# Maxima of two heads in one score product, with Q turned in pairs of heads and the second heads moved by transfers

## What was changed

Q's columns are laid without zeros, two heads to a block of 32 rows, so two transposes turn a batch, and ScalarE copies half as much, into the even places of `QT`. The keys are laid three times: as before with the row of ones, and twice more, once in rows 0 to 15 and once in rows 16 to 31 with zeros elsewhere, so that one product of 256 columns gives the scores of both heads for their maxima. The odd heads are brought to rows 0 to 15 of the odd places of `QT`, which the exponentials need, by four transfers per batch (`shift`); the maxima of a batch are sent after these have landed (`shifted`), since they overwrite row 16. In periods 0 to 2 searches of the weights' maxima, the load of two scales and the transfers of batch 0 are put elsewhere.

```diff
-        KT = sb("KT", [128, NB, S], f32)
+        KT = sb("KT", [128, NB, 3, S], f32)
-        Q = sb("Q", [S, RING, HG, G, 32], f32)
+        Q = sb("Q", [S, RING, HG // 2, G, 32], f32)
...
-        SEARCH = {1: [(0, 0), (0, 1), (0, 2)], 2: [(0, 3), (1, 0), (1, 1)], 3: [(1, 2), (1, 3)]}
+        SEARCH = {2: [(0, 0), (0, 1), (0, 2), (0, 3), (1, 0), (1, 1)], 3: [(1, 2), (1, 3)]}
...
+            def shift(b, groups=range(G)):
+                r = b % RING
+                if b == 0:
+                    sp.wait_ge(pads_ready, 1)
+                sp.wait_ge(qts_done, b + 1)
+                for g in groups:
+                    sp.dma_start(QT[32 * g:32 * g + HD, r, 1::2, :], QT[32 * g + HD:32 * g + 32, r, 0::2, :]).then_inc(shifted[r], 16)
...
             load_k(1)
+            shift(0, range(2))
             load_x(3)
             load_v(0)
...
                 sp.wait_ge(nmt_done, b + 1)
+                sp.wait_ge(shifted[r], rows_in(b))
-                for q in range(2 if b == 0 else 4):
+                for q in range(3 if b == 0 else 4):
...
             for p in range(NB):
                 maxima(p)
                 loads(p)
+                if there(p + 1):
+                    shift(p + 1)
...
-            vec.memset(Q[:, :, :, :, HD:], 0.0).then_inc(pads_ready, 1)
+            vec.memset(QT[:, :, 1::2, :], 0.0).then_inc(pads_ready, 1)
...
                 row_max(p, 0)
+                if p == 2:
+                    for w, c in SEARCH[p][:3]:
+                        abs_max(w, c)
...
-                for w, c in SEARCH.get(p, ()):
+                for w, c in SEARCH.get(p, ())[3 if p == 2 else 0:]:
...
-                sc.copy(QT[:, b % RING, :, :], P_QT[:, :].rearrange("p (h s) -> p h s", h=HG)).then_inc(qts_done, 1)
+                sc.copy(QT[:, b % RING, 0::2, :], P_QT[:, 0:2 * S].rearrange("p (j s) -> p j s", j=HG // 2)).then_inc(qts_done, 1)
+            def first_shift():
+                act.wait_ge(pads_ready, 1)
+                act.wait_ge(qts_done, 1)
+                for g in range(2, G):
+                    act.dma_start(QT[32 * g:32 * g + HD, 0, 1::2, :], QT[32 * g + HD:32 * g + 32, 0, 0::2, :]).then_inc(shifted[0], 16)
...
-                for q in range(2, 4):
-                    act.dma_start(QT[HD::32, 0, :, 32 * q:32 * q + 32], NMT[32 * q:32 * q + G * HG, 0, :]).then_inc(nm_row[0], 16)
+                act.wait_ge(shifted[0], rows_in(0))
+                act.dma_start(QT[HD::32, 0, :, 96:128], NMT[96:96 + G * HG, 0, :]).then_inc(nm_row[0], 16)
...
             q_out(0)
+            first_shift()
...
                 if p == 0:
                     first_maxima()
-                    load_scales()
...
+                if p == 1:
+                    load_scales()
...
-                for hh in range(HG):
-                    last = tr(P_QT[:, hh * S:(hh + 1) * S], Q[:, b % RING, hh, :, :].rearrange("p g d -> p (g d)"), IDF[:, :])
+                for j in range(HG // 2):
+                    last = tr(P_QT[:, j * S:(j + 1) * S], Q[:, b % RING, j, :, :].rearrange("p g e -> p (g e)"), IDF[:, :])
...
-            def s_max(b, g, hh):
+            def s_max(b, g, j):
-                return mm(P_S[:, g, hh * S:(hh + 1) * S], QT[rows, b % RING, hh, :], KT[rows, b, :],
+                return mm(P_S[:, g, 2 * j * S:2 * (j + 1) * S], QT[rows, b % RING, 2 * j, :],
+                          KT[rows, b, 1:3, :].rearrange("p h t -> p (h t)"),
                           start=True, stop=True, tile_position=(32 * g, 0))
...
-                return mm(P_S[:, g, :], KT[rows, b, :], QT[rows, b % RING, :, :].rearrange("p h s -> p (h s)"),
+                return mm(P_S[:, g, :], KT[rows, b, 0, :], QT[rows, b % RING, :, :].rearrange("p h s -> p (h s)"),
...
-            pe.wait_ge(pads_ready, 1)
...
-    kt = _np.zeros((4, 32, B, T), ctx.dtype)
-    kt[:, 0:16] = ctx.reshape(B, T, 4, 16).transpose(2, 3, 0, 1)
-    kt[:, 16] = 1.0
+    kt = _np.zeros((4, 32, B, 3, T), ctx.dtype)
+    kt[:, 0:16, :, 0] = kt[:, 0:16, :, 1] = kt[:, 16:32, :, 2] = ctx.reshape(B, T, 4, 16).transpose(2, 3, 0, 1)
+    kt[:, 16, :, 0] = 1.0
```

More of the change, by code:

```diff
@@ L129, in chunk @@
             return next(c for c, (i, j) in enumerate(chunks) if i <= b < j)
+        shifted = [sem(f"shifted{i}") for i in range(RING)]
         x_in = [sem(f"x_in{c}") for c in range(len(CX))]
@@ L218, in heads @@
             if t is Q:
-                return Q[:, b % RING, :, :, 0:HD]
-            return X[:, b, :].rearrange("p (g h d) -> p h g d", g=G, h=HG)
+                return Q[:, b % RING, :, :, :]
+            return X[:, b, :].rearrange("p (g j e) -> p j g e", g=G, j=HG // 2)
         def there(b):
@@ L242, in load_k @@
                 a, b = CK[c]
-                sp.dma_start(KT[:, a:b, :], kt[:, a:b, :]).then_inc(kt_in[c], 16)
+                sp.dma_start(KT[:, a:b, :, :], kt[:, a:b, :, :]).then_inc(kt_in[c], 16)
             def load_v(c):
@@ L796, in maxima @@
                     wait(pe, pr_done, 2 * (p - 2) + j)
-                    for hh in range(HG):
+                    for pair in range(HG // 2):
                         for g in (2 * j, 2 * j + 1):
-                            last = s_max(p, g, hh)
+                            last = s_max(p, g, pair)
                     last.then_inc(smax_done, 1)
@@ L1024 @@
         'x': _np.asarray(inputs['x']).transpose(1, 0, 2),
-        'kt': kt.reshape(128, B, T),
+        'kt': kt.reshape(128, B, 3, T),
         'v1': v1,
```

## What the kernel has to compute

```python
q, k, v = layernorm(x), ctx, ctx
scores = einsum("bghsd,bgtd->bghst", qh, kh) * 0.25
out = einsum("bghst,bgtd->bghsd", softmax(scores, -1), vh)
x = x + out.reshape(b, s, 256) @ Wc.T + bc
xq = fake_quant(layernorm(x), s1, -8, 7)
h = relu(xq @ fake_quant(W1).T + b1q)
out = x + fake_quant(h, s2, 0, 15) @ fake_quant(W2).T + b2q
```

## Baseline

| what | value |
|---|---|
| median of 3 runs | 144.38 us |
| the profiled execution: own time, span | 144.39 us, 142.5 us |
| TensorE matmul, VectorE busy | 126.4 us (89%), 113.5 us (80%) |
| ScalarE, GpSimd busy | 89.0 us (62%), 85.1 us (60%) |
| from 20 to 40 us: TensorE, VectorE | 16.16 of 20 us, 18.81 of 20 us |
| from 52.5 to 100 us: TensorE, VectorE | 45.30 of 47.5 us, 42.70 of 47.5 us |
| from 0 to 10, 10 to 20, 20 to 30 us: share of the transfer engines | 0.72, 0.70, 0.42 |
| granted TensorE clock from 10 to 20 us, elsewhere to 130 us | 0.83, 1.00 |

### One profiled run, no edit

How to read it: one execution, slowest core, us unless ns; L and a number is a source line. 1 busy time by engine, 2 the same in 40 slices (tenths; PEclk the granted TensorE clock), 3 DMA queues, 4 the chain that set the end, 5 groups by cost and what they waited for, 6 DMA issues and landing times.

```text
span 142.5 us, 3476 instructions
## 1 busy us (share of the span) xinstructions
PE 126.4 (89%) x1180; PEld 79.8 (56%) x1188; DVE 113.5 (80%) x233; ACT 89.0 (62%) x151; POOL 85.1 (60%) x189
## 2 busy tenths in 40 slices
PE   7995989977788899999996999999999999879981
PEld 2473564545455575657465684847544444567750
DVE  4499569998989899798899897999998658754452
ACT  4132775938585889876793465665768574368650
POOL 3571699789896789888888464252628253660000
PEclk9999689999999999999999999999999999999999
DMA  3983795240004000000000011010100101112222
GB/s 106 285 288 104 223 373 188 32 137 24 2 1 138 17 0 7 1 1 2 5 1 1 9 37 34 12 39 0 39 7 4 37 0 37 41 37 74 78 71 74
DMA packets 7927, 9.14 MB, mean 64 GB/s; under 512 B 3171, under 2 KB 5862, under 8 KB 7910
## 3 DMA queue, kind: packets, MB, share of 16 engines
q1 hardware_dynamic: 5560, 6.55, 14.8%
q10 hardware_dynamic: 2350, 2.37, 5.3%
HBM read 6.69 MB, written 2.10 MB: 62 GB/s over the span
## 4 chain that ended last, share of the span: by engine, by line
PE 49%; DVE 26%; issue 8%; ACT 5%; POOL 5%; ACTq 2%; DMA 2%; DVEq 0%; POOLq 0%
DVE NMAX L493 11%; PE P_S L759 8%; PE P_S L764 8%; PE P_PJ L826 7%; PE P_H L860 5%; PE P_AT L870 5%; PE P_AT L813 4%; PE P_S L870 4%; DVE AS L516 3%; PE P_QT L860 2%; DVE AMX L463 2%; PE P_QT L754 2%; ACT YT L646 2%; DVE ON L520 2%; DMA X<-in_x 2%
## 5 line engine op out<-in xcount | busy, mean ns | idle before, releaser
L620 ACT ACTIVATE PR<-P_S 128x1024 f32<-128x1024 f32 x32 | 32.7, 1023 | 19.5 <-PE P_S L764 19.3
L493 DVE TENSOR_REDUCE NMAX<-P_S 128x8 f32<-128x1024 f32 x32 | 38.5, 1209 | 5.9 <-PE P_S L759 5.5
L764 PE MATMUL P_S<-QT,KT 32*128 32x512 f32 x128 | 37.1, 652 | 4.8 <-DVE NMAX L493 4.6
L759 PE MATMUL P_S<-KT,QT 32*128 32x128 f32 x512 | 36.9, 287 | 2.0 <-ACT QT L625 2.0
L759 PEld LDWEIGHTS P_S<-KT,QT 32*128 32x128 f32 x512 | 31.3, 190 | 3.5 <-ACT QT L625 3.5
L655 ACT ACTIVATE HF<-P_H,B,SC 128x512 f32<-128x512 f32 (+1 forms) x24 | 16.9, 706 | 13.4 <-PE P_H L860 13.2
L764 PEld LDWEIGHTS P_S<-QT,KT 32*128 32x128 f32 x128 | 10.2, 186 | 18.7 <-issue 17.5
L375 POOL TENSOR_SCALAR VE<-MV,SC 128x1 f32<-128x1 f32 x16 | 5.8, 363 | 22.9 <-DVE MV L511 22.1
L826 PE MATMUL P_PJ<-WCT,ONT 128*128 128x256 f32 x64 | 17.3, 392 | 2.2 <-DVE ONT L526 1.9
L535 DVE TENSOR_SCALAR HM<-HF 128x1024 f32<-128x1024 f32 (+2 forms) x22 | 11.8, 545 | 8.3 <-ACT HF L655 5.3
L813 PE MATMUL P_AT<-PR,V 128*32 128x512 f32 x128 | 17.0, 604 | 0.1
(11 more groups left out here) (114 smaller groups left out, 206.0 us busy)
## 6 DMA issues: line engine op xcount, KB each, us to landing
out_x<-X SPq DMA_DIRECT2D x16, 128.0 KB, 1.8
X<-in_x SPq DMA_DIRECT2D x3, 512.0 KB, 5.8
W1R<-in_w1t ACTq DMA_DIRECT2D x2, 512.0 KB, 5.5
W2R<-in_w2t ACTq DMA_DIRECT2D x2, 512.0 KB, 5.2
QT<-NMT SPq DMA_DIRECT2D x62, 2.0 KB
V<-in_v SPq DMA_DIRECT2D x2, 256.0 KB, 4.1
KT<-in_kt SPq DMA_DIRECT2D x1, 512.0 KB, 3.9
V<-in_v SPq DMA_DIRECT2D x1, 512.0 KB, 5.1
```

Source lines behind the costliest of these rows:

```text
L493: vec.tensor_reduce(NMAX[:, b % 2, 2 * HG * j:2 * HG * (j + 1)].rearrange("p (g h) -> p g h", h=HG), P_S[:, 2 * j:2 * j + 2, :].rearrange( ...
L620: sc.activation(PR[:, b % 2, 2 * j:2 * j + 2, :], P_S[:, 2 * j:2 * j + 2, :], ACT.Exp).then_inc(pr_done, 1)
L759: return mm(P_S[:, g, hh * S:(hh + 1) * S], QT[rows, b % RING, hh, :], KT[rows, b, :], start=True, stop=True, tile_position=(32 * g, 0))
L764: return mm(P_S[:, g, :], KT[rows, b, :], QT[rows, b % RING, :, :].rearrange("p h s -> p (h s)"), start=True, stop=True, tile_position=(32 ...
```

## A guess before measuring

TensorE was taken to bound the steady stretch, about 6.6 us a period. Sum: 144.4 - 2.5 for shorter turns and copies + about 5 for transfers = 147 us; predicted 146.6 us, between 141.8 and 150.5.

## Timing with the edit

Run time went up by 9.4%.

The kernel takes 158.01 us (median of 4 runs, 157.25 to 159.10) against 144.47 us before it in the same runs: a ratio of 1.094, with an interval of 1.085 to 1.103. It is 13.5 us slower; the forecast was 146.6 us, at most 150.5. The profiled execution took 159.10 us.

A forecast was written before the change was run, and what follows sets the result against it.

The forecast's parts named there:

- The direction and the mechanism of the waits: Periods 1 to 3: second heads queue behind loads, the maxima rows follow after they land, and TensorE loses time.
- the early loss: Transfers and larger keys on the queue before batches up to 4: about 5 us added to the kernel's time.
- The landing of batch 1's second heads: Behind 512 KB of x, at about 18.5 us; maxima rows at about 22.5, after 2.2 us issue and 2 us landing.
- The 2 us lost in period 3: TensorE's loss from batch 1's maxima rows landing at about 22.5 us, after the second heads: 2 us.
- the stalls behind the two later pieces of keys: 768 KB and 1.5 MB of keys ahead of batches 2 and 4 push their second heads back: 2 to 3 us.
- VectorE's searches would give time back: Searches done in the gaps were to return part of the 2 to 3 us lost behind the keys; no size given.
- The gain of the shorter turns: Q's turn, two transposes for four: 0.22 us a period, 2 us over some nine periods in which TensorE sets the pace.
- half as many products for the maxima give nothing beside the exponentials: Steady block of scores: exponentials alone fill it and columns stay the same, so halving the maxima products gives about nothing.

## Looking back

### Why the prediction was wrong

**The main cause, as measured.** The loss comes from the transfers of the second heads, above all from the wait that they put in front of the maxima rows. With four transposes in place of the transfers, and all else of the change kept, the kernel took 0.9989 times the time before (0.9933 to 1.0045). With idle transfers of the same size at the same places it took 1.030 times the time before (149.57 us), and 1.108 times (160.68 us) once the rows also waited for them, with the kernel before at 144.87: 11.4 of 15.7 us are the wait, 4.3 us the transfers' presence on the queue, lost in the first 24 us.

**The direction and the mechanism of the waits were right.** The forecast was that the second heads of batch 1 would land behind 512 KB of x, their maxima rows after them, and that TensorE would stand still in period 3; and the same behind the larger keys. The waits are there: TensorE stood 3.79 us in period 3, 2.23 us in period 6, and 12.0 us in all, for rows of the maxima.

**The step that failed is the size of the early loss, put at about 5 us in all.** Measured by the end of each batch's maxima, the changed kernel fell 15.8 us behind by batch 8: 5.2 us in period 3, 4.8 in period 6, and 2.3, 1.4 and 1.3 in periods 2, 5 and 8, for which the forecast had no term. Three things were mis-sized or left out:

- The landing of batch 1's second heads was put at 18.5 us and its rows' at 22.5. SyncE stood 5.5 us for the heads and could issue the rows only at 22.52, and TensorE had the last at 26.40. The 2 us lost in period 3 were 5.2: the period took 34.27 - 22.96 = 11.31 us where it had taken 6.08.
- I took the stalls behind the two later pieces of keys to be 2 to 3 us together. Behind the smaller, of 768 KB, period 4 lost 0.2 us, but period 6, behind the 1.5 MB, took 10.55 us for 5.79. The queue is a loop of its own: issue of the heads, landing, issue of the rows, which takes 6.24 us in its steady state, about as long as a period. So the queue can hardly catch up after a delay behind a load; nor could TensorE later, which was busy all of 94.87 to 113.34 us. The transfers of the heads have a median landing of 1.9 us, nearly a third of the loop. The Trainium skill, "DMA: Bandwidth & Descriptors", section "Anatomy of one DMA — SWDGE (gpsimd) path", gives about 2.0 us as the fixed part of a transfer, measured for GpSimd's transfers, and says that a wait on a semaphore happens on the issuing sequencer before dispatch. Here SyncE's transfers of 16 KB are near that figure with 1.9 us, and the wait stood on the issuing queue, 28.6 us in all.
- The clock was left out. After the waits of periods 3 and 6 TensorE's granted clock was 0.50 (26.4 to 30.0 us), the lower of its two levels, and 0.58 on average (53.25 to 60.7 us). A block of scores of 1.12 us then took 2.07 us. It wasn't so after every wait: after one of 2.27 us, in period 5, a block took 1.12 us. In period 2 the clock was low without a long wait for rows (0.50 from 13.4 to 21.7 us, for 0.76 before). Of the 5.2 us lost in period 3, 3.79 are the wait itself; the first slow block of scores accounts for 0.95 of the other 1.4. The share of the clock was not tried by itself.

**That VectorE's searches would give time back did not come about.** VectorE's busy time hardly changed (113.9 us for 113.5), and the trace shows no net refund: the lag only grows up to batch 8.

**The gain of the shorter turns was sized about rightly where it came, but it came late.** It was put at 0.22 us a period for nine periods. The periods that end with batches 13 and 14 took 6.32 and 6.34 us where two steady ones before had taken 6.63 and 6.64, so 0.3 us; 0.22 of it is read at the turns, where the projection now follows after 0.22 us for 0.44. But the lag fell only from 15.84 at batch 11 to 14.49 at batch 15: 1.35 us in place of 2. In the periods that end with batches 9 to 11 nothing was won, although TensorE no longer waited for rows there; why is not shown. That half as many products for the maxima give nothing beside the exponentials was right: the block took 1.12 us after and 1.13 before.

**What the bytes and the order are worth.** With the transfers and their waits in place, keys laid once gave 154.09 us (one run) for 158.01, and the second heads issued ahead of the loads 146.12 us once and 150.47 to 150.91 three times. Without the transfers the same bytes, with the new order, cost nothing that can be measured. So the load did harm through what waited behind it.

### What to carry to other kernels

Before a small transfer is put between two steps that were joined by one, draw the loop on its queue: issue of the first, landing, issue of the second, and the loads that stand ahead; if it is as long as a period, as here 6.24 of 6.3 us, it can't catch up after a delay. Where data only has to come 16 rows higher, reading the source 16 columns further on in more transposes was cheaper than transfers of 1.9 us, even though a transpose is on the busiest engine: two fewer had shortened a period by 0.22 us at the turns. And a stall of TensorE may cost more than its length: look at the granted clock of the blocks that follow it.

### What the runs showed of the hardware that was not expected

- Halving the number of products at equal columns does save time where nothing runs beside them: the maxima of batch 0 took 1.16 us in 16 records of 256 columns, where 32 records of 128 columns had taken 1.72 us, both at full clock. Beside the exponentials the same change saved nothing. Before, then after:

```profile
6.56 1.72 PE L759 MATMUL P_S<-KT,QT 32*128 32x128 f32 x32 [0.24 <-ACT QT L625]
```

```profile
6.00 1.16 PE L793 MATMUL P_S<-KT,QT 32*128 32x256 f32 x16
```

- Issuing is no constant on SyncE's queue. The four transfers of the second heads took 2.59 us to issue in most steady periods and 3.57 us at 13.38, with the transfer engines busy at 0.89; but also 3.19 us at 92.99, with these engines at 0.08. The longest single one took 1.35 us, the median 0.63. What makes an issue long is not shown.
